# Four edits to a four-layer fp32 kernel: the top-k share as a tensor product, a convolution that streams its Toeplitz matrices, weights turned beside routing, and expert weights stored in two parts

### What is the reference?

```python
# layers 0, 1 and 2, feed-forward: 8 experts, each token's expert outputs weighted by comb
logits = normed @ router_w.T                 # layer 2
top_v, top_i = jax.lax.top_k(_softmax(logits), 2)
gates = _softmax(top_v)                      # comb: gates at top_i, 0 elsewhere
gu = h @ w_gate_up.T                         # layer 2 weights come as (out, in)
out = out + comb[:, e, None] * (_silu(gate) * up @ w_down.T)
...
# layer 3, attention: 4 heads, 120 keys, the 32 best scores of each row kept
topv, topi = jax.lax.top_k(scores, 32)
probs = _softmax(topv, axis=-1)
attn_mean = attn.mean(axis=1)
# layer 3, s4d: causal convolution over 128 tokens with one kernel K[d] per channel
y = jnp.fft.irfft(jnp.fft.rfft(x, n=2*L, axis=1) * Kf.T[None], n=2*L, axis=1)[:, :L]
```

### What was edited?

In `shares`, a tensor_scalar with a per-partition scalar becomes a tensor_tensor with a broadcast operand. In `convolution` the operands change places: the 32 token columns are TensorE's weights and the Toeplitz matrix is streamed, four channels writing the four 32-partition quarters of one bank; ScalarE copies the bank, four transposes a step turn it, and VectorE copies that into `y`. Loops are unrolled, and a load waits for the step that frees its buffer instead of for the whole batch of four. The turning of layer 2's weights moves into the block of `routing("top2")`, with all copies on ScalarE, and routing's scratch moves out of their way. In `feed_forward`, the expert weights of the first 512 tokens are stored by a DMA of their own and read back before the rest is stored.

```diff
             n = 2 if kind == "product" else 1
-            scratch = [0]
-            def cut(cols):
-                scratch[0] += cols
-                return big_b[:, scratch[0] - cols:scratch[0]]
+            beside = kind == "top2"
+            scratch = {"a": 9600, "b": 9600 if beside else 0}
+            def cut(cols, where="b"):
+                scratch[where] += cols
+                return (big_a if where == "a" else big_b)[:, scratch[where] - cols:scratch[where]]
...
-            pairs = cut(B * E * E)
-            second = cut(B * E)
+            pairs = cut(B * E * E, "a" if beside else "b")
+            second = cut(B * E, "a" if beside else "b")
+            assert max(scratch.values()) <= 12288
...
                     if kind == "top2":
+                        for q, lot in enumerate(l2_lots):
+                            act.wait_ge(*l2_turned(q + 1))
+                            cols = len(lot) * P
+                            act.copy(big_b[:, q * GT:q * GT + cols], banks[q % 8][:, 0:cols]).then_inc(l2_copied.sem, 1)
                         act.wait_ge(*exps(2))
                         act.activation(second, second, ACT.Exp).then_inc(exped.sem, 1)
@@ -1283,6 +1291,16 @@
                             then(dve.scalar_tensor_tensor(out=keep[:], in0=keep[:], scalar=gates[:, 7:8], in1=top, op0=ALU.mult, op1=ALU.mult))
                     routed.close(chain.n)
+                if kind == "top2":
+                    @block.tensor
+                    def _(pe):
+                        pe.wait_ge(*l2_in(64))
+                        for q, lot in enumerate(l2_lots):
+                            if q >= 8:
+                                pe.wait_ge(*l2_copied(q - 7))
+                            for i, block_in in enumerate(lot):
+                                ins = pe.transpose(banks[q % 8][:, i * P:(i + 1) * P], block_in, ident[:])
+                            ins.then_inc(l2_turned.sem, 1)
...
+                    sp.wait_ge(*cwT_ok[0](1))
+                    sp.dma_start(cw_dram[:, 0:GT], cwT[:, 0:GT]).then_inc(cw_stored.sem, 16)
+                    sp.wait_ge(*cw_stored(16))
+                    weights(0, True)
                     for s in cwT_ok:
                         sp.wait_ge(*s(NG // 2))
-                    sp.dma_start(cw_dram, cwT).then_inc(cw_stored.sem, 16)
-                    sp.wait_ge(*cw_stored(16))
-                    weights(0, True)
+                    sp.dma_start(cw_dram[:, GT:], cwT[:, GT:]).then_inc(cw_stored.sem, 16)
+                    sp.wait_ge(*cw_stored(32))
                     with sp.Fori(1, NG) as g:
                         weights(g, False)
...
-        def l2_weights():
...
-            def copies(eng, parity, copy):
-                for q in range(parity, len(lots), 2):
-                    eng.wait_ge(*made(q + 1))
-                    cols = len(lots[q]) * P
-                    copy(big_b[:, q * GT:q * GT + cols], banks[q % 8][:, 0:cols]).then_inc(used[parity].sem, 1)
-            with nc.Block() as block:
-                @block.tensor
-                def _(pe):
-                    pe.wait_ge(*l2_in(64))
-                    for q, lot in enumerate(lots):
-                        if q >= 8:
-                            pe.wait_ge(*used[q % 2](q // 2 - 3))
-                        for i, block_in in enumerate(lot):
-                            ins = pe.transpose(banks[q % 8][:, i * P:(i + 1) * P], block_in, ident[:])
-                        ins.then_inc(made.sem, 1)
...
-                @block.scalar
-                def _(act):
-                    copies(act, 0, act.copy)
-                @block.vector
-                def _(dve):
-                    copies(dve, 1, dve.tensor_copy)
+        l2_blocks = [gu_in[:, c, :] for c in range(48)] + [shared_in[:, c, :] for c in range(2)]
+        l2_blocks += [down_in[:, e, c * P:(c + 1) * P] for e in range(E) for c in range(3)] + [shared_down_in]
+        l2_lots = [l2_blocks[i:i + 4] for i in range(0, len(l2_blocks), 4)]
+        l2_turned, l2_copied = sig("l2_turned"), sig("l2_copied")
...
-                        dve.tensor_scalar(share[u], inverse, quarter_mask[:, n:n + 1], None, ALU.mult).then_inc(share_ok.sem, 1)
+                        dve.tensor_tensor(share[u], inverse, quarter_mask[:, n:n + 1].to_broadcast([P, HEADS3]), ALU.mult).then_inc(share_ok.sem, 1)
...
+            kept = [big_b[:, u * GT:(u + 1) * GT] for u in range(2)]
+            conv_bank, turn_bank = banks[0:2], banks[4:6]
...
                     sp.wait_ge(*kernel_stored(16))
-                    with sp.Fori(0, n_steps // RING) as i:
-                            sp.wait_ge(*conv_made(RING * i))
-                            src = bass.AP(kernel_dram.tensor, (RING * i + u) * (CH * 2 * P), [[1, P], [2 * P, CH], [1, P]])
-                            sp.dma_start(toeplitz[u], src).then_inc(t_in[u].sem, 16)
+                    for step in range(n_steps):
+                        if step >= RING:
+                            sp.wait_ge(*conv_made(step - RING + 1))
+                        src = bass.AP(kernel_dram.tensor, step * (CH * 2 * P), [[1, P], [2 * P, CH], [1, P]])
+                        sp.dma_start(toeplitz[step % RING], src).then_inc(t_in[step % RING].sem, 16)
                 @block.scalar
                 def _(act):
-                    with act.Fori(0, NG // 2) as i:
-                        for u in range(2):
-                            g = 2 * i + u
-                            act.wait_ge(*x_flipped(g + 1))
-                            act.copy(xnT[:, bass.ds(g * GT, GT)], banks[2 + u][:, :]).then_inc(x_rev_ok.sem, 1)
+                    for g in range(NG):
+                        act.wait_ge(*x_flipped(g + 1))
+                        act.copy(xnT[:, g * GT:(g + 1) * GT], banks[2 + g % 2][:, :]).then_inc(x_rev_ok.sem, 1)
+                    for step in range(n_steps):
+                        act.wait_ge(*conv_made(step + 1))
+                        if step >= 2:
+                            act.wait_ge(*y_turned3(step - 1))
+                        act.copy(kept[step % 2], conv_bank[step % 2][:, :]).then_inc(conv_kept.sem, 1)
...
-                    with pe.Fori(0, NG // 2) as i:
-                        for u in range(2):
-                            g = 2 * i + u
-                            pe.wait_ge(*x_rev_ok(2 * i))
-                            pe.matmul(banks[2 + u][:, :], flip[:], x_in[:, bass.ds(g * G, G), :].rearrange("p b d -> p (b d)"),
-                                      start=True, stop=True).then_inc(x_flipped.sem, 1)
+                    def turn(step):
+                        pe.wait_ge(*conv_kept(step + 1))
+                        if step >= 2:
+                            pe.wait_ge(*y_ok(step - 1))
+                        for k in range(4):
+                            ins = pe.transpose(turn_bank[step % 2][:, k * P:(k + 1) * P], kept[step % 2][:, k * P:(k + 1) * P], ident[:])
+                        ins.then_inc(y_turned3.sem, 1)
+                    for g in range(NG):
+                        if g >= 2:
+                            pe.wait_ge(*x_rev_ok(g - 1))
+                        pe.matmul(banks[2 + g % 2][:, :], flip[:], x_in[:, g * G:(g + 1) * G, :].rearrange("p b d -> p (b d)"),
+                                  start=True, stop=True).then_inc(x_flipped.sem, 1)
                     pe.wait_ge(*x_rev_ok(NG))
-                    with pe.Fori(0, n_steps // RING) as i:
-                        for u in range(RING):
-                            step = RING * i + u
-                            pe.wait_ge(*t_in[u](16 * i + 16))
-                            pe.wait_ge(*y_ok(RING * i + max(u - 1, 0)))
-                            for c in range(CH):
-                                ins = pe.matmul(banks[u % 2][:, c * B:(c + 1) * B], toeplitz[u][:, c, :],
-                                                x_rev[:, :, bass.ds(step * CH + c, 1)].rearrange("p b a -> p (b a)"), start=True, stop=True)
-                            ins.then_inc(conv_made.sem, 1)
+                    for step in range(n_steps):
+                        pe.wait_ge(*t_in[step % RING](16 * (step // RING) + 16))
+                        if step >= 2:
+                            pe.wait_ge(*conv_kept(step - 1))
+                        for c in range(CH):
+                            k, q = divmod(c, 4)
+                            ins = pe.matmul(conv_bank[step % 2][32 * q:32 * q + 32, k * P:(k + 1) * P], x_rev[:, :, step * CH + c],
+                                            toeplitz[step % RING][:, c, :], start=True, stop=True)
+                        ins.then_inc(conv_made.sem, 1)
+                        if step:
+                            turn(step - 1)
+                    turn(n_steps - 1)
                 @block.vector
                 def _(dve):
-                    with dve.Fori(0, n_steps // RING) as i:
-                        for u in range(RING):
```

(19 more changed lines are left out.)

### Where does the old version spend its time?

One profiled execution on the slowest core, in us unless ns is written; L12 is line 12 of the kernel. 1 busy time (PEld: TensorE's weight loads), 2 busy tenths in 40 slices (PEclk: granted clock), 3 DMA queues, 4 the chain that ended last, 5 costly groups with the idle time before them and its releaser, 6 DMA issues. The chain is left out here.

```text
span 2838.7 us, 37986 instructions
## 1 busy us (share of the span) xinstructions
PE 2449.6 (86%) x10966; PEld 1411.7 (50%) x10966; DVE 1540.6 (54%) x3871; ACT 1035.8 (36%) x2115; POOL 1224.5 (43%) x1144
## 2 busy tenths in 40 slices
PE   4998799999999978886989996999999966666685
PEld 3887444444444445554447875444444433334533
DVE  5897322222222279995348885232222269994375
ACT  2555222222222246652235552222222246663061
POOL 4870244444444465551450001444444456663331
PEclk9999699999999989996999996999999987776595
DMA  7000000000000030000310000111111100002201
GB/s 188 1 2 0 22 25 26 26 26 26 26 23 26 15 95 1 0 0 2 89 30 1 0 0 3 44 34 33 30 33 33 30 1 1 0 0 60 59 0 30
DMA packets 67331, 73.88 MB, mean 26 GB/s; under 512 B 13809, under 2 KB 40187, under 8 KB 67227
## 3 DMA queue, kind: packets, MB, share of 16 engines
q1 hardware_dynamic: 59012, 64.89, 8.2%
q10 hardware_dynamic: 8191, 7.91, 1.1%
q0 software_dynamic: 48, 0.13, 0.0%
HBM read 70.29 MB, written 2.62 MB: 26 GB/s over the span
## 5 line engine op out<-in xcount | busy, mean ns | idle before, releaser
L1463 POOL TENSOR_TENSOR big_b<-big_b 128x512 f32<-128x512 f32 x288 | 363.6, 1267 | 463.8 <-PE psum L1365 334.1
L1441 DVE TENSOR_TENSOR big_b<-big_b,psum 128x512 f32<-128x512 f32 x296 | 203.5, 688 | 555.7 <-PE psum L1381 531.8
L1415 ACT ACTIVATE big_b<-psum 128x512 f32<-128x512 f32 x296 | 176.8, 597 | 572.4 <-PE psum L1379 571.8
L1463 POOL TENSOR_TENSOR big_a<-big_a 128x512 f32<-128x512 f32 x192 | 242.6, 1267 | 310.3 <-PE psum L1365 237.7
L1441 DVE TENSOR_TENSOR big_a<-big_a,psum 128x512 f32<-128x512 f32 x200 | 137.5, 687 | 374.8 <-PE psum L1381 362.7
L1365 PE MATMUL psum<-big_b,big_a 128*128 128x512 f32 x512 | 262.6, 595 | 3.7 <-POOL big_b L1463 3.7
L1379 PE MATMUL psum<-xnT,big_a 128*128 (+1 forms) x512 | 262.4, 594 | 1.0 <-DVE big_b L1335 1.0
L1381 PE MATMUL psum<-xnT,big_a 128*128 (+1 forms) x512 | 262.4, 594 | 0.0
L1415 ACT ACTIVATE big_a<-psum 128x512 f32<-128x512 f32 x200 | 119.4, 597 | 387.6 <-PE psum L1379 386.9
L525 POOL TENSOR_TENSOR all_rstd<-all_spread,minus_half 128x4 f32<-128x4 f32 x64 | 65.7, 1074 | 382.6 <-DVE all_spread L487 382.6
L1365 PE MATMUL psum<-big_a,big_b 128*128 128x512 f32 x400 | 205.3, 595 | 3.8 <-POOL big_a L1463 3.5
(11 more groups left out here) (343 smaller groups left out, 4664.0 us busy)
## 6 DMA issues: line engine op xcount, KB each, us to landing
big_b<-expert_weights SPq DMA_DIRECT2D x64, 256.0 KB, 3.1
big_a<-expert_weights SPq DMA_DIRECT2D x64, 256.0 KB, 3.2
big_b<-expert_weights SPq DMA_DIRECT2D x64, 128.0 KB, 3.1
big_a<-kernel_pad SPq DMA_DIRECT2D x8, 1024.0 KB, 9.9
big_a<-in_L_ffn_w_gate_dram ACTq DMA_DIRECT2D x1, 2048.0 KB, 10.2
big_a<-in_L_ffn_w_up_dram ACTq DMA_DIRECT2D x1, 2048.0 KB, 15.3
out_dram<-x SPq DMA_DIRECT2D x8, 256.0 KB, 2.3
big_a<-in_L_ffn_down_w_dram SPq DMA_DIRECT2D x1, 1536.0 KB, 6.9
```

The costliest lines, as they stand in the source:

```text
L1415: act.activation(acted[c % 2], gate_bank[c % 2][:, :], ACT.Silu).then_inc(silu_ok.sem, 1)
L1441: dve.tensor_tensor(product[c % 2], acted[c % 2], up_bank[c % 2][:, :], ALU.mult).then_inc(prod_ok.sem, 1)
L1463: ins = pool.tensor_tensor(hidden[c % 3], product[c % 2], weight[k % RING], ALU.mult)
```

### How fast was the old version?

| what | value |
|---|---|
| median of 3 runs | 2841.48 us |
| the profiled execution: time | 2840.43 us |
| the profiled execution: span | 2838.7 us |
| mean granted TensorE clock of it | 0.908 |
| TensorE busy | 2449.6 us (86%) |
| TensorE weight loads busy | 1411.7 us (50%) |
| VectorE busy | 1540.6 us (54%) |
| ScalarE busy | 1035.8 us (36%) |
| GpSimd busy | 1224.5 us (43%) |
| DMA reads of the Toeplitz matrices | 8 of 1024 KB, 9.9 us from issue to landing |

### Did it help?

Run time went down by 2.9%.

The changed kernel takes 2758.28 us (median of 4 runs, 2753.85 to 2759.89) against 2841.59 us of the kernel before beside it: a ratio of 0.9708, 95% interval 0.9693 to 0.9722, 83 us less. The profiled execution's span goes from 2838.7 to 2752.1 us, 86.6 us less. Stages are parted by meetings of all engines, so each start of a stage is a mark in both traces, and the differences add up.

A forecast was written before the change was run, and what follows sets the result against it. Four changed stages were taken to lie on the path, each block ending before the next begins, so gains add: 30 + 10.5 + 13 + 17 = 70.5 us less, giving 2771 us, between 2748 and 2800.

The forecast's parts named there:

- The convolution: Convolution stage: 11 us less from shorter steps, plus the load wait, less 2 us for a longer tail; 17 us less.
- a step of 16 channels at 5.5 us: Convolution: estimated time of a new step, against 6.9 us a step before at a granted clock of 0.50.
- The four transposes: Convolution: a step gains four transposes, priced from 2.03 us for eight instructions at the low clock.
- The least that the DMA allows: Convolution: DMA allows no less than 4.1 us a step, from 30 us at 0.55 for four.
- 11 us of shorter steps: Convolution: steps of 5.5 us instead of 6.9 us save 11 us in all.
- 6.3 us of wait: Convolution: the wait for the second batch of loads, 6.3 us, counted as saved.
- 2 us of tail: Convolution: a longer tail after the change, 2 us taken off the gain.
- Top-k: Top-k's 32 tiles: a tensor product that doesn't wait for GpSimd saves 1.0 us in nearly every tile, about 30 us.
- its way to the slower side: Strongest slower case: tensor product waits too, 128-column streams don't overlap, split stores delay the second group; 2850 us; slower 0.01.
- The first group: Expert layers' first group: earlier, smaller store brings weights about 4 us sooner; 4.5 us in each of three layers, 13 us.
- a little from the clock: First group: a little more from the clock beside about 4 us of earlier weights, together 4.5 us a layer.
- Layer 2's weights: Between layer 2's routing and the expert weights' transposes: TensorE idle and ScalarE nearly so during routing, so 10.5 us go.

### Why was the prediction right, and where it was wrong?

Forecast were 70.5 us less, the sum of four gains; measured were 83 us, and 86.6 us between the two profiled executions. The direction, the four places and their adding up were right. The sizes of three of the four gains were not. That the forecast came within 13 us of the measured time is in part luck: two gains were forecast too small, by 19 and 5 us, and two too large, by 8 and 1 us.

**The convolution: 17 us forecast, 36.3 us measured; the main cause of the outcome.** The forecast took a step of 16 channels at 5.5 us at the lower level of the clock. In the changed kernel the 32 matmul instructions of a step take 1.24 us and the four transposes 0.66 us, so that TensorE is done before the next matrices are there, and the loads pace the steps, 3.1 to 3.6 us apart, where they were 6.8 us apart. With the swapped operands kept but the second four loads held back as before, the convolution took 41.2 us, against 72.8 us before and 36.5 us with the whole change: the earlier loads bring 4.7 us, and the swapped operands together with the unrolled loops 31.6 us, 2.7 us of them in the flip products. No run swapped the operands and left the loops rolled, so what the unrolling brought of the rest is not shown apart. With the earlier loads alone in the kernel before, the steps stay 6.8 us apart and the kernel gains 5 us.

Three things were mis-sized, and the sum had a slip. The four transposes were priced from eight instructions of 2.03 us at the low clock, but four transposes are four instructions here and took 1.11 us at that clock. The least that the DMA allows was given as 4.1 us a step, from a DMA share of 1.00 as the most; the trace shows shares of 1.08 at 289 GB/s and steps 3.1 to 3.6 us apart. The third is the matmuls: 39 ns for an instruction at the full clock, where before 128 of them took 27.5 us at 0.50, 215 ns each. That factor of 5.5 has three parts. The clock is a factor of 2: the first 32 instructions of the old convolution, at a granted clock of 1.00, were 112 ns apart. With narrow weights (and unrolled loops) but neighbours in the same quarter of the bank it was 80 ns. With neighbours in four quarters it was 39 ns. The slip: 11 us of shorter steps and 6.3 us of wait less 2 us of tail are 15.3 us, not the 17 us that entered the sum. The Trainium skill, "TensorEngine Tiling (Array Packing)", "When to Use Tiling", advises for a streamed dimension of 32 to swap the operands and use four column tiles; the trace agrees, with 6.8 us a step at a clock of 0.50 before, and 1.24 us of matmuls and 0.66 us of transposes at 1.00 after.

**The clock was part of it.** TensorE's granted clock was 0.50 (1.2 GHz) through the last four steps of the kernel before, which it worked through without a pause, and 1.00 (2.4 GHz) and 0.91 in the changed convolution, although there it waits for DMA between steps. The forecast took the low clock over from the old steps. At the low clock a new step is 3.2 us (2.07 + 1.11), which still fits under the loads' pace, so the clock shortens the work but is not what set the new convolution's end. The old steps are another matter. Their first one ran at the full clock (window, us, then busy us and count of PE, PEld, DVE, ACT, POOL, granted clock, DMA share, GB/s, in the kernel before):

```profile
2610.50:2613.00 2.50, 2.36 (x21) 2.36 (x22) 0.00 (x0) 0.00 (x0) 0.00 (x0) 1.00 1.19 298
2615.00:2617.00 2.00, 2.00 (x11) 2.00 (x11) 0.60 (x1) 0.00 (x0) 0.00 (x0) 0.50 0.00 0
```

At 112 ns an instruction an old step of 32 would take 3.6 us, an estimate from these rows, about the pace of the loads. By that estimate the swap is worth as much as it is because the old form ran at the low clock for seven of its eight steps. Why it did so stays open.

**Top-k: 30 us forecast, 21.9 us measured. This step failed in its reason.** The forecast said that a tensor product of four elements would not wait for GpSimd. It does wait for GpSimd's second pass over the kept scores, a product of two tensors: where it started 0.11 to 0.19 us behind that pass it took 1.02 to 1.10 us, in 9 of 32 tiles. These nine, at 0.9 us too much each, are the 8 us that are missing. In 20 tiles it started at the same recorded time as the pass and took 0.16 us, and in 3 it ran beside GpSimd's first pass. Before, the tensor_scalar started in the same instant as the second pass in 27 tiles (in one both at 2503.52 us) and took 1.22 us. So at a tie the tensor product wins and the tensor_scalar loses, and that, not freedom from waiting, is what the edit brought. Two runs show that it is the meeting with the second pass that costs. The old tensor_scalar, moved one search round later, fell to 229 ns in the median, though the stage gained only 9 us by it. The new tensor product, made only 0.2 us later by a second reciprocal, rose to 998 ns, and the stage went back to 285.9 us, against 286.1 us before the change. So the gain is real but rests on a meeting of two engines within 0.2 us. The Trainium skill, "SBUF — State Buffer", "Who interferes with whom", states that a VectorE instruction with two inputs in SBUF contends with a GpSimd instruction that reads SBUF, and that the order of issue decides who blocks. The trace agrees for the second pass, with 1.02 us behind its start. It does not for the first pass, which reads SBUF too: two products beside it took 0.16 and 0.17 us. The forecast named the waiting as its way to the slower side but gave it too little weight.

**The first group: 13 us forecast, 18.2 us measured.** The forecast was 4 us of earlier expert weights in each of layers 0, 1 and 2 and a little from the clock. The wait was sized well: GpSimd's first product came 7.2 to 7.5 us after the first gate product and now comes 3.0 us after it, 4.3 to 4.5 us sooner. What was too small is what stands behind the wait. TensorE ran dry for 3.3 to 3.5 us, and then its clock fell: in layer 2 it was 0.98 in the 3.5 us without work and 0.53 in the 3.5 us of work behind them. In the first 16 us it got through 25 and 22 instructions in layers 2 and 1, and 38 now. At 0.43 us each, the 13 and 16 more are 5.6 and 6.9 us, close to the 5.0 and 6.7 us that the stages show. With the store put back in one piece, the changed kernel took 2777.54 us, 17 us more by the ratios, and layer 3's attention began 19.3 us later; layer 2's first 16 us then held 21 instructions at a clock of 0.79.

**Layer 2's weights: 10.5 us forecast, 9.2 us measured.** The turning went beside routing as forecast, 11.0 us off the path. But TensorE is now idle for 7 us between these transposes and the expert weights', whose 32 transposes take 5.41 us at a granted clock of 0.71 and not 3.65 us: 1.8 us are given back.

### What carries over to other kernels?

Where a matmul streams few columns against wide weights, swap the operands, and send neighbours to different quarters of the output's partitions; then look at what feeds it, since here the loads took over as the limit, and matmuls of twice the time (2.57 us a step instead of 1.24) cost 1.1 us of the convolution in the trace and nothing that the kernel's time shows. A small VectorE instruction beside GpSimd can cost what GpSimd's running instruction has left, as it did here beside a product of two tensors and did not beside a comparison with a constant. So look at the spread of its duration, not at its median alone, and at which of the two starts first. What a wait ahead of TensorE costs is the wait and the products at the low clock behind it: here 18 us for three waits, in each of which GpSimd began 4.3 to 4.5 us late and TensorE stood for 3.3 to 3.5 us.

### What did the runs show of the hardware that was not expected?

A tensor product of four elements that starts at the same recorded time as GpSimd's product of two tensors runs at once, in 0.16 us, and the GpSimd instruction takes 1.23 us instead of 1.20 us, as if it were the one that waits then. A tensor_scalar that starts at the same instant as that pass loses, with 1.22 us.

TensorE's clock rose while it made nothing but transposes. In the kernel before it had been idle, with a granted clock of 0.50 between 1743 and 1753 us; then came only transposes, and between 1757.7 and 1760.0 us the clock was 1.00. The first matmuls at 1769.2 us ran at full speed, two instructions of 512 columns in 1.10 us.

```profile
1743.00:1753.00 10.00, 0.00 (x0) 0.00 (x0) 9.24 (x10) 0.42 (x1) 0.00 (x0) 0.50 0.00 0
1757.70:1760.00 2.30, 2.30 (x24) 2.30 (x23) 1.82 (x3) 1.44 (x3) 0.00 (x0) 1.00 0.00 0
```

TensorE without a pause does not always get the full clock, nor keep it. The old convolution began at 1.00 and fell to 0.50 between 2613 and 2615 us in the midst of unbroken work. In its last four steps TensorE was busy for 27.50 of 29.0 us with wide weight loads and 32 streamed columns, at 0.50 throughout. Which property of these instructions kept the clock low was not tried.

```profile
2641.20:2670.20 29.00, 27.50 (x128) 27.36 (x128) 4.08 (x5) 0.00 (x0) 0.00 (x0) 0.50 0.39 96
```
